# Attention and routed experts on one core: the maxima score ahead of the exponential score in TensorE's order

## The edit

Within each j the two calls change places: the maxima score is issued first, with its wait for the ring where j is even, and the exponential score with its wait for the `st` bank second. Nothing else differs.

```diff
--- before.py
+++ after.py
@@ -569,10 +569,10 @@
                 if exp:
                     pe_wait(b_loaded[t], B_LOADS * (i + 1))
                 for j in range(KT):
+                    if maxima:
+                        max_scores(s, t, j)
                     if exp:
                         exp_scores(s, t, j)
-                    if maxima:
-                        max_scores(s, t, j)
 
                     if j % 2 == PV_AT:
                         b, half = j // BATCH - LATE, j // 2 % 2
```

## The computation

```python
xn = layernorm(x)                                     # (1, 4096, 256)
qkv = (xn @ Wqkv + bqkv).reshape(b, s, H, 3 * HD)     # H = 16, HD = 16
q, k, v = qkv[..., :HD], qkv[..., HD:2 * HD], qkv[..., 2 * HD:]
scores = einsum('bqhd,bkhd->bhqk', q, k) / sqrt(HD)
attn = softmax(scores, axis=-1)
out = einsum('bhqk,bkhd->bqhd', attn, v).reshape(b, s, e)
attention = out @ Wout + bout
ffn = one of 8 experts per row, chosen by argmax(xn @ wr + br)   # two layers with gelu
result = x + attention + ffn
```

## The kernel as it stood

| what | value |
|---|---|
| median of 3 runs | 2990.14 us (2989.12 to 2992.44) |
| profiled execution, its own time | 2988.69 us |
| span of the profile | 2986.9 us |
| TensorE matmul, busy | 2862.4 us, 96% |
| VectorE, busy | 2523.0 us, 84% |
| ScalarE, busy | 2370.3 us, 79% |
| GpSimd, busy | 1015.1 us, 34% |
| 1000 to 2000 us, busy: TensorE, VectorE, ScalarE | 981.86, 989.67, 927.04 us |
| granted TensorE clock in that stretch | 1.00 of full speed |

### One profiled run, no edit

How to read it: one execution, slowest core, us unless ns; L and a number is a source line. 1 busy time by engine, 2 the same in 40 slices (tenths; PEclk the granted TensorE clock), 3 DMA queues, 4 the chain that set the end, 5 groups by cost and what they waited for, 6 DMA issues and landing times.

```text
span 2986.9 us, 101830 instructions
## 1 busy us (share of the span) xinstructions
PE 2862.4 (96%) x26610; PEld 1135.1 (38%) x26610; DVE 2523.0 (84%) x2535; ACT 2370.3 (79%) x4498; POOL 1015.1 (34%) x2872
## 2 busy tenths in 40 slices
PE   6789999999999999999999999999999999899998
PEld 3412333333333333333333333333333333288887
DVE  5499999999999999999999999999999999421111
ACT  4338999999999999999999999999999999812222
POOL 1113333333333333333333333333333333324443
PEclk9969999999999999999999999999999999999999
DMA  6412333333333332333332333333333333265564
GB/s 200 130 28 61 63 63 63 63 61 61 63 63 63 61 62 62 63 63 63 64 64 63 63 63 63 63 63 63 63 63 63 63 63 63 63 232 206 200 203 147
DMA packets 315807, 250.84 MB, mean 84 GB/s; under 512 B 250098, under 2 KB 291320, under 8 KB 297592
## 3 DMA queue, kind: packets, MB, share of 16 engines
q1 hardware_dynamic: 308122, 234.10, 32.7%
q0 software_dynamic: 7648, 16.29, 1.8%
HBM read 186.77 MB, written 31.24 MB: 73 GB/s over the span
## 4 chain that ended last, share of the span: by engine, by line
PE 91%; DVE 3%; issue 2%; SPq 2%; DMA 1%; POOL 0%; ACT 0%; POOLq 0%; DVEq 0%; ACTq 0%
PE pv L549 38%; PE st L522 36%; PE ring L632 5%; PE st L643 5%; PE ring L531 3%; DVE chunk_max L835 2%; SPq L325 1%; PE ring L608 1%; PE st L465 1%; SPq L331 1%; DVE stats L774 0%; DMA b_sb<-b 0%; PE st L621 0%; DMA wide<-o_rows 0%; PE ring L475 0%
## 5 line engine op out<-in xcount | busy, mean ns | idle before, releaser
L835 DVE TENSOR_REDUCE chunk_max<-ring 128x1 f32<-128x1024 f32 x2048 | 2377.0, 1218 | 29.3 <-PE ring L531 12.9
L714 ACT ACTIVATE big<-st 128x512 f32<-128x512 f32 x4096 | 2184.6, 599 | 257.3 <-PE st L522 184.0
L549 PE MATMUL pv<-big,v_unit 128*32 128x256 f32 x16384 | 1284.9, 391 | 32.3 <-ACT pv_sb L707 31.8
L531 PE MATMUL ring<-keys,queries 48*128 48x512 f16 x4096 | 1279.6, 386 | 14.3 <-DVE chunk_max L835 12.5
L522 PE MATMUL st<-queries,keys 51*128 51x512 f16 x4096 | 1268.2, 381 | 11.8 <-issue 11.2
L522 PEld LDWEIGHTS st<-queries,keys 51*128 51x128 f16 x4096 | 333.2, 93 | 989.5 <-issue 884.6
L549 PEld LDWEIGHTS pv<-big,v_unit 128*32 128x32 f32 x16384 | 339.7, 108 | 618.0 <-issue 608.0
L1011 POOL TENSOR_TENSOR o_pairs<-o_in 128x256 f32<-128x256 f32 x128 | 93.5, 731 | 863.5 <-DMA o_in<-pv_sb 863.5
L531 PEld LDWEIGHTS ring<-keys,queries 48*128 48x128 f16 x4096 | 342.1, 93 | 94.5 <-issue 48.6
L734 ACT ACTIVATE big<-ring,b_sb 128x256 f32<-128x256 f32 x184 | 77.1, 471 | 242.1 <-PE ring L632 242.1
L632 PE MATMUL ring<-v_unit,v_all 128*128 128x256 f32 x736 | 162.8, 379 | 1.3 <-DMA b_sb<-b 0.8
(11 more groups left out here) (101 smaller groups left out, 948.8 us busy)
## 6 DMA issues: line engine op xcount, KB each, us to landing
keys<-k_parts SPq DMA_DIRECT2D x256, 256.0 KB
v_all<-w SPq DMA_DIRECT2D x46, 1024.0 KB, 6.9
keys<-k_parts SPq DMA_DIRECT2D x256, 128.0 KB
o_in<-pv_sb SPq DMA_DIRECT2D x1024, 32.0 KB
queries<-max_parts SPq DMA_DIRECT2D x384, 1.0 KB
x_sb<-x SPq DMA_DIRECT2D x4, 1024.0 KB, 9.8
xn_rows<-wide SPq DMA_DIRECT2D x4, 1024.0 KB, 4.6
q_parts<-wide SPq DMA_DIRECT2D x32, 128.0 KB
```

Source lines behind the costliest of these rows:

```text
L531: ins = nc.tensor.matmul(ring[:, c % 2, half, :], queries[0:SPLIT_ROWS, t, qt * P:(qt + 1) * P], keys[0:SPLIT_ROWS, t, kc * KCHUNK + half ...
L549: last = nc.tensor.matmul(pv[c:c + VCOL, lo:hi], v_unit[:, t, j, :], probs[:, j % PBUFS, lo:hi], start=(j < 4 and lo == 0), stop=(j >= KT ...
L714: nc.scalar.activation(probs[:, j % PBUFS, :], st[:, j % STBUFS, :], ACT.Exp, scale=0.25).then_inc(st_taken, 1)
L835: nc.vector.tensor_reduce(chunk_max[:, t, c // NKC, c % NKC:c % NKC + 1], ring[:, c % 2, :, :].rearrange("p a b -> p (a b)"), axis=X_AXIS, ...
```

## A guess before measuring

The prediction took a loop through ScalarE and TensorE to set the step length: 2990 us less most of 126 x 0.06 = 8 us gave likeliest 2984 us, range 2967 to 2998.

## On the chip

New time over old: 1.0087, so slower.

The changed kernel takes 3016.38 us (3015.0 to 3018.45) against 2990.27 us for the kernel before in the same runs: a ratio of 1.0087, 95% interval 1.007 to 1.0104. It is slower, and 18 us above the top of the predicted range.

A forecast was written before the change was run, and what follows sets the result against it.

The forecast's parts named there:

- the three engines are nearly equally loaded: Where the change acts: TensorE, VectorE (one maximum per 1,024 scores) and ScalarE (one exponential per score tile) were taken as about equally busy.
- the end of ScalarE's exponentials sets the start of the next step's value products: At a step's start: after 25 exponentials (13.62 us), the next step's second exponential score gets its buffer, then value products follow.
- on the loop only the order of the last two products counts: At a step's start: value products can follow the exponential score that began 0.06 us sooner, 8 us over 126 steps.
- the loop: The cycle through ScalarE and TensorE, from one copy of the value sums to the next, said to set step length.
- VectorE's 0.18 us: At a step's start: VectorE's wait for the late maxima score, 0.18 us, should go but mostly become slack.
- The forecast's upper bound: Over all 126 steps: at most 126 x 0.18 = 23 us gained if VectorE does set the pace.
- The forecast's case for a slower kernel: Near the copy of the value sums: exponential scores behind VectorE's ring wait hold ScalarE up 0.31 us per step, 3029 us.

## Review

### Why the prediction was wrong

**The cause of the 26 us.** In mid-step VectorE is the slowest of the three engines at 1.13 us per chunk, and TensorE's queue stops at the wait for the ring until VectorE has freed a half: the trace has this wait taken 0.04 us after VectorE's end through the last nine chunks of every step. The waits that stand behind that one are taken one after the other, about 0.24 us each. Before, one exponential score with its wait for a bank stood ahead of the ring wait and one behind it; the change put both behind. So the last of a chunk's four products has its weights loaded 0.60 to 0.65 us after VectorE's end instead of 0.38 to 0.45 us, although no bank was late: the two waits for a bank are taken 0.24 and 0.49 us behind the ring wait, in chunk after chunk. Before, TensorE catches up on VectorE, at 1.11 us per chunk, all through mid-step; after the change it is pinned behind VectorE at 1.14 us and arrives about 0.2 us later at the end of the step. The step's last exponentials are later by as much, the second exponential score of the next step waits for the bank of the last one, and VectorE waits for the maxima scores behind it. Each step is 0.2 us longer, 26 us over 126 steps.

That it is the place of the waits and not the order of the products is shown by one run: with the products in the changed order and only the first bank wait moved back ahead of the ring wait, the kernel took 2987.51 us (ratio 0.999) and the last weight load stood at 0.36 to 0.44 us again. With the change made in the second of each two pairs of scores alone (odd j), which leaves one wait behind the ring wait, it took 2984.35 us; with the change in the first alone (even j), which puts two behind it, 3047.51 us. The kernel before took 2993.52 us beside these two.

The number of waits behind the ring wait does not give the size of the loss. With two of them the four kernels that were run lost 26 to 54 us: with the first pair alone changed, a maxima score was the last product of a chunk, and VectorE's own pace fell from 1.13 to 1.155 us per maximum.

**What the prediction had right.** That the three engines are nearly equally loaded (981.86, 989.67 and 927.04 us busy in 1,000 us), and that the end of ScalarE's exponentials sets the start of the next step's value products by way of a bank: these moved together, by 0.19 and 0.17 us, in the steps shown of the two kernels.

**The step that failed: "on the loop only the order of the last two products counts", 0.06 us gained per step.** The sum looked at the start of a step and took mid-step as unchanged, with VectorE outside the loop, and in the page nothing is seen to wait there: TensorE's idle time ahead of its maxima scores is 14.3 us over the whole profile before, and 47.4 us after. But TensorE's queue can be held at a wait while TensorE itself is still busy with what it was given earlier; that hold shows in no row of idle time. It shows in the constant distance from VectorE's end to the last weight load, chunk after chunk (0.39 us in the median before, 0.60 us after). Through that hold VectorE is in the loop, and each wait behind it is a term of the sum that was left out: 0.2 us per step lost instead of 0.06 us gained.

**VectorE's 0.18 us, which was to become slack.** The maxima scores do stand ahead of the bank wait now, and at the step's start the second one begins 0.21 us ahead of the exponential score (1529.72 and 1529.93). VectorE's wait stayed nonetheless, 0.23 us in the step shown, because everything there is later by the 0.2 us lost in mid-step; in sum its idle time ahead of the maxima went from 29.3 to 53.0 us. The forecast's upper bound, 126 times 0.18 us, was too high as well: the whole profile before has 55 such waits, not one in each of the 126 steps, and 12.9 us in all.

**The forecast's case for a slower kernel: exponential scores held 0.31 us by the ring wait, for 3029 us, given little weight.** It named the right wait and the wrong place. At the spot that it took, right at the copy of the value sums, the exponential score is indeed late: 0.08 us after the copy starts instead of 0.42 us ahead of it. It costs nothing: the next value products start 0.93 us after the copy, as they did before (0.94 us). What costs is the exponential score's own wait behind the ring wait in the chunks after it, where no idle time was visible. That 3029 lies nearer to the measured 3016.38 us than 2984 does is luck: with exponential scores still behind the ring wait, but one bank wait moved ahead of it, the kernel took 2987.51 us.

### What to carry to other kernels

In TensorE's queue here, the waits behind the one that was fulfilled last were paid one by one after it, even when their values had long come. Put the wait that is fulfilled last as late as the data allow, and move waits that are there anyway ahead of it where their values come earlier. Do not add any: one spare wait per chunk directly ahead of the ring wait still cost 33 us (3022.42 less 2989.44). To find such a wait, measure the distance from the end of the work that releases it to what follows, over many turns: if it is constant, look whether the queue is held there, even if no idle time is shown. Where the trace records the waits themselves, as here, the time at which each is taken shows it directly.

### What the runs showed of the hardware

A stand-alone wait on TensorE behind the one that holds the queue put off the last weight load by about 0.21 us with the register sum that computes its value (0.38 to 0.45 against 0.60 to 0.65 us), and by about 0.13 us for a repeated one that needs no sum (0.51 to 0.57 us). The records of the waits say the same: a wait with its sum is taken 0.243 us after the wait ahead of it, 0.15 us up to the sum and 0.09 us from there, and a repeated one without a sum 0.15 us after. A wait that was fulfilled before it was reached was not free: with 16 of them added to a step (1,984 more wait instructions in the trace) the kernel took 51 us more where they stood between the ring wait and the last product, and 33 us more where they stood directly ahead of the ring wait: 0.026 and 0.017 us for each.

The Trainium skill says in "TensorE: Matmul & The Clock Gate", section "Architectural detail: the array is 16× 32×32, not 1× 128×128", that TensorE's queue can pull weight loads ahead of products in flight. The trace agrees: in the changed kernel the weights of the second maxima score are loaded at 1526.92, while it starts at 1527.13 and the first, from 1526.91 on, is still running. The last exponential score's load came at 1527.13 only, behind the two waits. What makes up the 0.15 and 0.09 us of a wait stays open.
